# Expert loop of a mixture layer: slots of 32 rows instead of 64, four weight sets per step instead of two

## The diff under test

The slots have 32 rows, and there are 96 of them: a step still takes 128 rows, but four slots, and there are 24 steps instead of 32. Of the four weight sets of a step, the first is read in place by TensorE, the second is copied from the resident tensor by ScalarE and the third by VectorE (two new rings of five places of 768 columns), and the fourth comes by DMA as before, in a ring of six places instead of eight. A step has four gate-and-up matmuls with 32 stationary columns each (before: two with 64) and eight down matmuls (before: four). The six first DMA requests are tied to the shared expert's progress (two at once, two after its first chunk, two after its second), and a request goes out when the step five before it is done (before: seven). The table that finds each slot's expert has 96 x 32 entries instead of 64 x 32. Some buffers move onto others that are free by then.

```diff
@@ -43,12 +43,13 @@
 EXPERTS = 32
 INNER = 256
 WROW = 2 * INNER + INNER // P * C
-SLOT_ROWS = 64
-SLOTS = 64
+SLOT_ROWS = 32
+SLOTS = 96
+SIDE = P // SLOT_ROWS
 RUNS = SLOTS * SLOT_ROWS // P
 ROW = C + 1
 ROUNDER = 2.0 ** 23
-assert SLOTS >= TOK // SLOT_ROWS + EXPERTS - 1 and RUNS % 4 == 0
+assert SLOTS >= TOK // SLOT_ROWS + EXPERTS - 1 and RUNS % 8 == 0
 
 
 CONST = {}
@@ -675,23 +676,22 @@
         f_rank = carve(CT)
         f_upto, f_place = (carve(EXPERTS * TILES) for _ in range(2))
         f_tiles, f_first, f_upto_slot, f_ones = (carve(EXPERTS) for _ in range(4))
-        f_slot_cmp = carve(SLOTS * EXPERTS)
         f_slot_row, f_place_row = carve(SLOTS), carve(TILES)
         f_slot_at, f_row = sb("slot_at", [P, SLOTS], I32), sb("row", [P, TILES], U32)
         f_to = sb("to", [P, RUNS], U32)
         f_gx = [carve(ROW) for _ in range(8)]
         f_gxt = [carve(P) for _ in range(2)]
-        f_sg = [carve(INNER) for _ in range(2)]
-        f_sh = [carve(INNER) for _ in range(2)]
-        f_sht = [carve(INNER) for _ in range(2)]
+        f_sg, f_sh = ([a[:, i * INNER:i * INNER + INNER] for i in range(2)] for a in f_gated)
+        f_sht = [f_h[0][:, i * INNER:i * INNER + INNER] for i in range(2)]
         f_gy = [carve(C) for _ in range(4)]
-        f_w = [carve(WROW) for _ in range(8)]
-        assert used[0] <= BACK_AT, used[0]
+        f_w = [carve(WROW) for _ in range(6)]
+        f_slot_cmp = arena[:, used[0]:used[0] + SLOTS * EXPERTS]
+        f_w_act, f_w_dve = ([carve(WROW) for _ in range(5)] for _ in range(2))
         f_back = arena[:, BACK_AT:ARENA]
         LN_F, LN_B = [0, 2 * STEPS], STEPS
 
         signals = ("ids xn xt xt_copied logits best scored scaled counts rank placed rows shared gated h y_shared down "
-                   "gx_t gxt gu sg sh sh_t sht y y_copied to").split()
+                   "gx_t gxt gu sg sh sh_t sht y y_copied to w_act w_dve").split()
         t = {n: sem("f_" + n) for n in signals}
         PER = {n: RUNS for n in signals}
         PER.update({n: STEPS for n in "xn xt xt_copied logits best y_shared down".split()})
@@ -699,7 +699,7 @@
         PER.update(shared=4 * STEPS, gated=2 * STEPS, h=2 * STEPS)
         gathered = [sem(f"f_gathered{c}") for c in range(STEPS)]
         scattered, returned = sem("f_scattered"), [sem(f"f_returned{j}") for j in range(4)]
-        slot_in, w_slot = [sem(f"f_slot_in{j}") for j in range(8)], [sem(f"f_w_slot{j}") for j in range(8)]
+        slot_in, w_slot = [sem(f"f_slot_in{j}") for j in range(8)], [sem(f"f_w_slot{j}") for j in range(6)]
 
         def f_pe(pe, k):
 
@@ -752,7 +752,11 @@
             expert_at = {}
 
             def find(s):
-                expert_at[s] = pe.value_load(f_slot_at[0:1, 2 * s:2 * s + 1], min_val=0, max_val=(EXPERTS - 1) * WROW)
+                expert_at[s] = pe.value_load(f_slot_at[0:1, SIDE * s:SIDE * s + 1], min_val=0, max_val=(EXPERTS - 1) * WROW)
+
+            def side_weights(s, at, n):
+                return (experts[:, bass.ds(expert_at[s] + at, n)], f_w_act[s % 5][:, at:at + n],
+                        f_w_dve[s % 5][:, at:at + n], f_w[s % 6][:, at:at + n])
 
             def turn_in(s):
                 pe.wait_ge(slot_in[s % 8], 16 * (RUNS // 8 * k + s // 8 + 1))
@@ -760,11 +764,13 @@
 
             def gate_up(s):
                 done(pe, "gxt", s + 1)
-                pe.matmul(bank[2 + s % 2][0:64, :], f_gxt[s % 2][:, 0:64], experts[:, bass.ds(expert_at[s], 2 * INNER)],
-                          start=True, stop=True)
-                pe.wait_ge(w_slot[s % 8], 16 * (RUNS // 8 * k + s // 8 + 1))
-                pe.matmul(bank[2 + s % 2][64:P, :], f_gxt[s % 2][:, 64:P], f_w[s % 8][:, 0:2 * INNER],
-                          start=True, stop=True).then_inc(t["gu"], 1)
+                done(pe, "w_act", s + 1)
+                done(pe, "w_dve", s + 1)
+                pe.wait_ge(w_slot[s % 6], 16 * (RUNS // 6 * k + s // 6 + 1))
+                for j, weights in enumerate(side_weights(s, 0, 2 * INNER)):
+                    rows = slice(SLOT_ROWS * j, SLOT_ROWS * j + SLOT_ROWS)
+                    mm = pe.matmul(bank[2 + s % 2][rows, :], f_gxt[s % 2][:, rows], weights, start=True, stop=True)
+                mm.then_inc(t["gu"], 1)
 
             def turn_h(s):
                 done(pe, "sh", s + 1)
@@ -776,13 +782,11 @@
             def down(s):
                 done(pe, "sht", s + 1)
                 done(pe, "y_copied", s - 1)
-                w_down = experts[:, bass.ds(expert_at[s] + 2 * INNER, 2 * C)]
                 for half in range(2):
-                    pe.matmul(bank[6 + s % 2][0:64, 0:C], f_sht[s % 2][:, half * P:half * P + 64],
-                              w_down[:, half * C:half * C + C], start=(half == 0), stop=(half == 1))
-                    mm = pe.matmul(bank[6 + s % 2][64:P, 0:C], f_sht[s % 2][:, half * P + 64:half * P + P],
-                                   f_w[s % 8][:, 2 * INNER + half * C:2 * INNER + half * C + C],
-                                   start=(half == 0), stop=(half == 1))
+                    for j, weights in enumerate(side_weights(s, 2 * INNER + half * C, C)):
+                        rows = slice(half * P + SLOT_ROWS * j, half * P + SLOT_ROWS * j + SLOT_ROWS)
+                        mm = pe.matmul(bank[6 + s % 2][SLOT_ROWS * j:SLOT_ROWS * j + SLOT_ROWS, 0:C], f_sht[s % 2][:, rows],
+                                       weights, start=(half == 0), stop=(half == 1))
                 mm.then_inc(t["y"], 1)
 
             for s in range(-1, RUNS + 2):
@@ -829,9 +833,20 @@
                 after(act, returned[s % 4], 16 * (RUNS // 4 * k + s // 4))
                 act.activation(f_gy[s % 4], bank[6 + s % 2][:, 0:C], ACT.Copy).then_inc(t["y_copied"], 1)
 
+            def copy_weights(s):
+                done(act, "y", s - 4)
+                at = act.value_load(f_slot_at[0:1, SIDE * s + 1:SIDE * s + 2], min_val=0, max_val=(EXPERTS - 1) * WROW)
+                act.activation(f_w_act[s % 5], experts[:, bass.ds(at, WROW)], ACT.Copy).then_inc(t["w_act"], 1)
+
+            done(act, "rows", 1)
+            act.wait_ge(loaded_experts, 16 * EXPERT_LOADS)
+            for s in range(2):
+                copy_weights(s)
             for s in range(-1, RUNS + 2):
                 if s + 1 < RUNS:
                     copy_in(s + 1)
+                if 0 <= s and s + 2 < RUNS:
+                    copy_weights(s + 2)
                 if 0 <= s < RUNS:
                     gate(s)
                 if 0 <= s - 2:
@@ -944,11 +959,22 @@
                 done(dve, "y", s - 1)
                 dve.tensor_copy(f_sht[s % 2], bank[4 + s % 2][:, 0:INNER]).then_inc(t["sht"], 1)
 
+            def copy_weights(s):
+                done(dve, "y", s - 4)
+                at = dve.value_load(f_slot_at[0:1, SIDE * s + 2:SIDE * s + 3], min_val=0, max_val=(EXPERTS - 1) * WROW)
+                dve.tensor_copy(f_w_dve[s % 5], experts[:, bass.ds(at, WROW)]).then_inc(t["w_dve"], 1)
+
+            done(dve, "rows", 1)
+            dve.wait_ge(loaded_experts, 16 * EXPERT_LOADS)
+            for s in range(2):
+                copy_weights(s)
             for s in range(0, RUNS + 1):
                 if s >= 1:
                     copy_h(s - 1)
                 if s < RUNS:
                     product(s)
+                if s + 2 < RUNS:
+                    copy_weights(s + 2)
             done(dve, "down", STEPS)
 
         def add_experts(dve, k, c):
@@ -999,9 +1025,9 @@
 
 
             def weights(s):
-                done(sp, "y", s - 7)
-                at = sp.value_load(f_slot_at[0:1, 2 * s + 1:2 * s + 2], min_val=0, max_val=(EXPERTS - 1) * WROW)
-                sp.dma_start(f_w[s % 8], w["experts"][:, bass.ds(at, WROW)]).then_inc(w_slot[s % 8], 16)
+                done(sp, "y", s - 5)
+                at = sp.value_load(f_slot_at[0:1, SIDE * s + 3:SIDE * s + 4], min_val=0, max_val=(EXPERTS - 1) * WROW)
+                sp.dma_start(f_w[s % 6], w["experts"][:, bass.ds(at, WROW)]).then_inc(w_slot[s % 6], 16)
 
             def fetch(s):
                 done(sp, "gx_t", s - 7)
@@ -1009,13 +1035,16 @@
                 sp.dma_start(f_gx[s % 8], sorted_x[k][s * P:s * P + P, :]).then_inc(slot_in[s % 8], 16)
 
             done(sp, "rows", 1)
-            for s in range(8):
+            for s in range(6):
+                if s % 2 == 0:
+                    done(sp, "down", s // 2)
                 weights(s)
             sp.wait_ge(scattered, 16 * TILES * (k + 1))
             for s in range(8):
                 fetch(s)
-            for s in range(8, RUNS):
-                fetch(s)
+            for s in range(6, RUNS):
+                if s + 2 < RUNS:
+                    fetch(s + 2)
                 weights(s)
             for j in range(4):
                 sp.wait_ge(returned[j], 16 * (RUNS // 4) * (k + 1))
```

## The program it belongs to

```python
def _swiglu(x, gw, uw, dw):
    return jax.nn.silu(x @ gw) * (x @ uw) @ dw
...
shared_out = _swiglu(x, shared_gate_w, shared_up_w, shared_down_w)
logits = x @ gate_w
topk_ids = jnp.argmax(logits, axis=-1)
topk_val = jnp.max(logits, axis=-1)
scores = jax.nn.sigmoid(topk_val)[:, None]
xs = x * scores
tokens_per_expert = jnp.zeros((E,), jnp.int32).at[topk_ids].add(1)
order = jnp.argsort(topk_ids)
sorted_x = xs[order]
g = _grouped_mm(sorted_x, routed_gate_w, tokens_per_expert)
u = _grouped_mm(sorted_x, routed_up_w, tokens_per_expert)
d = _grouped_mm(jax.nn.silu(g) * u, routed_down_w, tokens_per_expert)
inv = jnp.argsort(order)
routed_out = d[inv]
return (shared_out + routed_out).reshape(b, s, h)
...
x = x + _L0_attn_a_ref(_layernorm(x), ...)
x = x + _L0_ffn_ref(_layernorm(x), ...)
x = x + _L0_attn_b_ref(_layernorm(x), ...)
x = x + _L0_ffn_ref(_layernorm(x), ...)
return x
```

## Baseline

| | us |
|---|---|
| median of 3 runs (lowest to highest) | 746.67 (744.58 to 749.97) |
| profiled execution, its own time | 742.42 |
| its span | 740.6 |
| busy in the span: TensorE matmul / weight load | 550.5 / 339.1 |
| busy in the span: VectorE / ScalarE / GpSimd | 454.9 / 251.4 / 262.4 |
| expert loop of pass 0, of pass 1 (from the span's start) | 233 to 298, 660 to 728 |

### Profiler output for the unedited kernel

One profiled execution on the slowest core, in us unless ns is written; L12 is line 12 of the kernel. 1 busy time (PEld: TensorE's weight loads), 2 busy tenths in 40 slices (PEclk: granted clock), 3 DMA queues, 4 the chain that ended last, 5 costly groups with the idle time before them and its releaser, 6 DMA issues.

```text
span 740.6 us, 16854 instructions
## 1 busy us (share of the span) xinstructions
PE 550.5 (74%) x6606; PEld 339.1 (46%) x6608; DVE 454.9 (61%) x811; ACT 251.4 (34%) x565; POOL 262.4 (35%) x271
## 2 busy tenths in 40 slices
PE   0858668335738999019999999999997545669992
PEld 0313323114415555015776777677776433345551
DVE  1387877938812433474588878888788597324332
ACT  3433332111102454025444544454444002014540
POOL 1377765712460566230111121112111222705662
PEclk9989797655689999658999999999999756889997
DMA  5999300000062894300010001000000000527864
GB/s 148 419 334 113 33 1 0 0 0 1 11 193 63 270 275 150 99 0 12 13 31 17 17 17 31 17 17 17 20 17 7 2 0 3 175 82 217 273 203 132
DMA packets 52813, 63.55 MB, mean 86 GB/s; under 512 B 13632, under 2 KB 41088, under 8 KB 51712
## 3 DMA queue, kind: packets, MB, share of 16 engines
q1 hardware_dynamic: 49664, 56.17, 26.7%
q0 software_dynamic: 3072, 6.31, 2.4%
HBM read 50.88 MB, written 11.58 MB: 84 GB/s over the span
## 4 chain that ended last, share of the span: by engine, by line
PE 62%; DVE 16%; POOL 5%; issue 5%; another core or an unknown queue 5%; ACT 3%; DMA 2%; SPq 1%; DVEq 0%; POOLq 0%; ACTq 0%
PE psum L763 8%; PE psum L1145 8%; PE psum L1163 6%; PE psum L1226 4%; PE psum L1200 4%; PE psum L1184 4%; PE psum L781 3%; PE psum L773 3%; PE psum L740 2%; DVE arena L597 2%; POOL arena L510 2%; PE psum L1216 2%; PE psum L253 2%; PE psum L1208 2%
## 5 line engine op out<-in xcount | busy, mean ns | idle before, releaser
L1414 POOL TENSOR_TENSOR arena<-arena 128x1024 f32<-128x1024 f32 x16 | 37.8, 2362 | 216.3 <-DVE arena L1359 216.3
L991 POOL DMA_INDIRECT y_tok<-arena,to x64 | 62.3, 973 | 72.2 <-issue 40.0
L945 DVE COPY arena<-psum 128x256 f32<-128x256 f32 x64 | 27.1, 424 | 73.8 <-PE psum L773 37.2
L763 PE MATMUL psum<-experts,arena 128*64 x128 | 68.6, 618 | 0.0
L766 PE MATMUL psum<-arena 128*64 128x512 f32 x128 | 68.6, 618 | 0.0
L1145 PE MATMUL psum<-arena 128*128 128x512 f32 x128 | 62.7, 634 | 6.5 <-issue 6.5
L510 POOL TENSOR_TENSOR arena<-arena 128x512 f32<-128x512 f32 x32 | 52.3, 1655 | 29.9 <-DVE arena L597 29.9
L597 DVE TENSOR_TENSOR_SCAN arena<-arena 128x512 f32<-128x512 f32 x32 | 53.0, 1701 | 0.0
L1271 ACT ACTIVATE arena<-psum 128x512 f32<-128x512 f32 x64 | 38.2, 597 | 42.7 <-PE psum L1145 42.7
L781 PEld LDWEIGHTS psum<-experts,arena 128*64 128x64 f32 x256 | 30.9, 136 | 37.6 <-issue 34.7
L1163 PE MATMUL psum<-arena 128*128 128x128 f32 x384 | 46.7, 278 | 1.2 <-ACT arena L1276 1.0
(11 more groups left out here) (195 smaller groups left out, 1219.1 us busy)
## 6 DMA issues: line engine op xcount, KB each, us to landing
arena<-in_experts SPq DMA_DIRECT2D x64, 384.0 KB
experts<-in_experts SPq DMA_DIRECT2D x8, 1536.0 KB, 18.8
arena<-sorted_x SPq DMA_DIRECT2D x64, 64.5 KB
sorted_x<-zeros SPq DMA_DIRECT2D x2, 2048.0 KB, 24.9
arena<-in_w_qkv SPq DMA_DIRECT2D x16, 192.0 KB, 2.7
arena<-y_tok SPq DMA_DIRECT2D x8, 256.0 KB, 3.7
y_tok<-arena,to POOLq DMA_INDIRECT x64
arena<-in_w_out SPq DMA_DIRECT2D x16, 64.0 KB, 1.8
```

The costliest lines, as they stand in the source:

```text
L763: pe.matmul(bank[2 + s % 2][0:64, :], f_gxt[s % 2][:, 0:64], experts[:, bass.ds(expert_at[s], 2 * INNER)], start=True, stop=True)
L991: pool.indirect_dma_start(out=y_tok, out_offset=bass.IndirectOffsetOnAxis(ap=f_to[:, s:s + 1], axis=0), in_=f_gy[s % 4], in_offset=None).t ...
```

## Expected

The prediction took TensorE to bound the expert loop before the change and ScalarE after it. Savings of 2 x (12 + 5) = 34 us, loop plus the part ahead, off 746.67 gave 713 us, range 697 to 733.

## Measured

The edit saved 1.8% of the run time.

The changed kernel takes 734.55 us (median of 10 runs, 726.4 to 744.28) against 745.84 us of 10 runs of the kernel before (742.19 to 751.52): the medians differ by 11.3 us. Executions come in a fast and a slow state, and the ratio compares the fast ones alone: 0.9817, 95% interval 0.9771 to 0.9863, or some 13.6 us less. The profiled execution took 733.05 us; its span is 731.2 us.

The account below looks back on a forecast made before the run.

Parts of the forecast that it names:

- the forecast's term for the loop: Expert loop: 24 steps instead of 32 were to save 12 us in each of the two passes.
- its term for the part ahead of it: Ahead of the expert loop: spreading the weight requests was to save about 5 us a pass, net of the longer slot table.
- 24 steps of 2.2 us: Expert loop: 24 steps at 2.2 us, pipeline fill included, were to take 53 us instead of 65 a pass.
- A step costs TensorE what it did: Expert loop: four 32-column matmuls run side by side, so TensorE's step stays 2.03 us; eight fewer would save 16 us a pass.
- The strongest way to the other side: Expert loop: four weight streams run two after two, step 3.4 us, loop 82 us, total near 770 us; slower overall had 0.08.
- ScalarE then sets the pace: Expert loop: an added 0.81 us copy brings ScalarE to 1.74 us, about 2.1 with register load and gaps, limiting the step.
- stays below that: Expert loop: VectorE, at 0.75 us a step plus a copy of at most 0.9 us, stays below ScalarE's time.
- Spread requests should give back about 5 us a pass: Ahead of the loop: eight weight requests take 17.84 us to issue while engines stand; spreading them saves about 5 us a pass.

## Afterwards

### Why the prediction was wrong

The direction was right, the size was not: 34 us were forecast (713 us, range 697 to 733); 11.3 us came by the medians and 13.6 us by the ratio, and the time of 734.55 us lies just above the range. In the two profiled executions the passes are 13.8 us shorter; of the 20.2 us that are missing there, 12.1 belong to the forecast's term for the loop and 8.0 to its term for the part ahead of it.

**Main cause of the measured outcome.** Eight steps fewer a pass gave the gain, and a longer step took half of it back: 31 steps of 1.89 us became 23 of 2.25, 6.9 us less a pass, where 23 of 1.89 us would have been 15.1 us less. The step grew because the signals that TensorE's matmuls are done arrive late beside GpSimd's scatter when four matmuls of 32 columns run abreast: at a median of 1.37 us after the start of the last down matmul, against 0.30 us before the change. With the scatters moved behind the loop, the signal came after 0.32 us, the step was 1.93 us and the two loops were 14.6 us shorter than in the changed kernel (the whole kernel was longer, for the scatters then follow the loop). With the scatters left in and the matmuls put back to two of 64 columns, the step was 1.96 us and the loops 13.2 us shorter. With all weight copies of the loop left out, it was still 2.13 us.

**The step that failed: 24 steps of 2.2 us, "53 us instead of 65, 12 us less a pass".** Loop and tail together came out 5.6 and 6.3 us shorter. The 2.2 us were met, with 2.25, by luck, for ScalarE was to set them and did not (below). Fill and drain of the pipeline were mis-sized: of the 65 us before, only 59.1 lay between the first and the last gate-and-up matmul, and some 6 were fill and drain; the 53 held, by taking 2.2 for 2.1, 2.4 us for them. After the change the stretch is 60 us, 52 of steps and 8 around them.

**"A step costs TensorE what it did": right.** Four matmuls of 32 columns take 0.60 us, where two of 64 took 0.62, and the step without scatters is 1.93 us. The strongest way to the other side, streams running two after two with a step of 3.4 us, did not happen. The Trainium skill's page "TensorEngine Tiling (Array Packing)", section "Tiling Modes", gives four independent tiles for 128 rows by 32 columns, and the trace agrees in this.

**"ScalarE then sets the pace": wrong in mechanism, though its instructions were sized well.** The copy was put at 0.81 us and took 0.85; ScalarE's four instructions of a step last 1.76 us added up, against 1.74 in the forecast. But the forecast added a register load and gaps between instructions to reach 2.1 us, and in the changed kernel neighbouring instructions overlap instead: with the scatters out of the loop ScalarE was busy for 33.19 of 42 us, 1.53 us of each step of 1.93. With its copy left out of the changed kernel, the step still was 2.15 us. The busy rows of the kernel before could not show the late signals, for with two matmuls abreast none was seen: the scatter lay over the down matmuls there too, and the signal came after 0.30 us.

**VectorE "stays below that": right, with a side effect left out.** Its copy takes 0.56 us and lengthens the scatter beside it from 0.97 to about 1.2 us. The Trainium skill's page "SBUF — State Buffer", section "SBUF: two separate sides", says that a VectorE copy of this kind keeps GpSimd from writing the descriptors of its own DMA. The trace agrees as far as the length goes, for without VectorE's copy the scatter is back at 0.975 us. It is not the cause of the step, though: that was 2.16 us without VectorE's copy, and 1.96 us with it and two matmuls abreast.

**"Spread requests should give back about 5 us a pass": 0.8 and 1.2 us came.** The forecast read the 17.84 us that eight weight requests took to issue and the 9.36 us for which ScalarE stood beside them as cause and effect. With all six requests behind the scatters, the stretch was 3 us shorter again (33.2 and 32.4 us), but ScalarE still stood for 9.39 us and VectorE for 7.70 us, although the scatters alone moved data from 205 us until the first fetch of sorted rows at 218.99 us, at the end of these waits: waits as long are there without the requests. And the two operations of the slot table, grown from 2.28 to 3.35 us each, take 2.1 us more of VectorE's time. That these waits and the late signals in the loop are one thing is likely by their looks, and was not shown.

### What to carry to other kernels

Where an engine waits for another whose instruction ended long before, look at the gap itself: when a consumer begins 0.1 us after the producer's end in one kernel and 0.8 us after it in the next, as VectorE's copy behind the transposes did here, no sum of busy times will show what holds it. Before packing matmuls more narrowly in a loop that also issues indirect DMAs from GpSimd, measure that loop once with the DMA moved out. And when steps are counted, keep the fill and drain of the pipeline in a term of its own.

### What the runs showed of the hardware that was not expected

With four matmuls of 32 columns abreast, an indirect DMA on GpSimd in the same loop delays the semaphore updates of TensorE's down matmuls from 0.31 us after the last one's start to as much as 1.44 us, and with them those of the transposes behind, while TensorE goes on to the next matmuls. In the changed kernel and in the three runs without one copy or both, the late updates came either 0.55 to 0.7 or 1.26 to 1.45 us after the scatter's start; with two of 64 columns abreast and the same scatter the update came after 0.30 us in 24 of 27 recorded cases. Since the profile models the end of a matmul, the runs do not tell whether only the signal is late or the result too. Ahead of the loop, signals of full-width matmuls also stood for 5 us and more while the last scatters were in flight: with the weight requests moved behind the scatters, the update of shared-expert matmuls that ended at 213.44 us came at 219.01.
